# Time mix stage: residual rows of the feed-forward summed by TensorE and copied by ScalarE, high part of the gated rows written by ScalarE, first x in four transfers

### What is the reference?

```python
x = x + wkv(time_decay, time_first, layernorm(x), ctx_2048)     # B, T, C = 8, 256, 512
x2 = layernorm(x).reshape(-1, 512)
shared = x2 @ sw1.T * square(relu(x2 @ swg.T)) @ sw2.T           # hidden width 256
xl = x2 @ Wdown.T                                                # latent, width 128
probas = sigmoid(x2 @ Wg.T)                                      # 16 experts, top 8 chosen
... 16 experts over xl, weighted by the gates ...
x = x + shared + acc @ Wup.T
... second layer: attention with decay, and a second mixture of experts ...
```

### What does the change do?

The rows of the shared feed-forward of groups 0 to 2 get x added on TensorE: a product of the identity with the x tile is the last one accumulated into the bank, and ScalarE copies the bank over x, behind the normed rows of the following group. VectorE's `add_rows` is left for group 3 alone. ScalarE writes the high part of the hidden rows, between `squares` and `keys`; VectorE does both gating products, then the first add of y, then the two low parts. The first group of x comes in four transfers, each with its own semaphore, and the first statistics wait tile by tile.

```diff
--- before.py
+++ after.py
@@ -128,7 +128,7 @@
     LOGIT, LOGIT_T, LATENT, HIDDEN, ROWS = 0, 1, 2, 3, 7
     FILLS = 11
     ACT_READS = [LOGIT, LOGIT_T, LATENT, HIDDEN, HIDDEN + 2]
-    DVE_READS = [HIDDEN + 1, HIDDEN + 3, ROWS, ROWS + 1, ROWS + 2, ROWS + 3]
+    DVE_READS = [HIDDEN + 1, HIDDEN + 3]
     HALVES = 2
 
     with ExitStack() as ctx:
@@ -177,7 +177,7 @@
         prob_sum = sb("prob_sum", [P, NT])
         gate_t = xn[0][0:E0]
         relu2 = sb("shared_relu2", [P, HJ, GW])
-        hid = sb("shared_hid", [P, GW])
+        hid = sb("shared_hid", [P, HJ, GW])
         hidp = mem.pair("shared_hidp", [P, HJ, GW])
         turn_bank = [mem.bank(f"turn{i}") for i in range(2)]
         y_bank = [mem.bank(f"y{i}") for i in range(2)]
@@ -186,6 +186,7 @@
         norm_bank = turn_bank + y_bank
 
         x_loaded, ctx_loaded = sem("x_loaded"), sem("ctx_loaded")
+        first_loaded = [sem(f"first_x_loaded{i}") for i in range(GT)]
         small_loaded, w_loaded = sem("small_loaded"), [sem("w_loaded_even"), sem("w_loaded_odd")]
         w_hi_ready, w_lo_ready = sem("w_hi_ready"), sem("w_lo_ready")
         set_dve, set_pool, set_act = sem("set_by_dve"), sem("set_by_pool"), sem("set_by_act")
@@ -199,7 +200,8 @@
         y_ready, y_turned, y_added = sem("y_ready"), sem("y_turned"), sem("y_added")
         hi_ready, lo_ready = sem("xnt_hi_ready"), sem("xnt_lo_ready")
         filled, read_act, read_dve = sem("filled"), sem("read_by_act"), sem("read_by_dve")
-        relu2_ready, hidden_ready = sem("relu2_ready"), sem("hidden_ready")
+        relu2_ready, hidden_hi, hidden_ready = sem("relu2_ready"), sem("hidden_hi"), sem("hidden_ready")
+        rows_read = sem("rows_read")
         gate_ready, gate_turned, gate_t_ready = sem("gate_ready"), sem("gate_turned"), sem("gate_t_ready")
         gate_stored = sem("gate_stored")
         dve_moe, dve_gates = sem("dve_moe_steps"), sem("dve_gates_steps")
@@ -239,14 +241,16 @@
             def load_ctx(g):
                 sp.dma_start(ctx_t[:, :, :], ctx_in[:, :, g * GW:(g + 1) * GW]).then_inc(ctx_loaded, 16)
 
-            for g in range(NG):
+            for i in range(GT):
+                sp.dma_start(kept.x[:, i, :], x_in[:, i, :]).then_inc(first_loaded[i], 16)
+            for loaded in first_loaded:
+                sp.wait_ge(loaded, 16)
+            load_ctx(0)
+            sp.wait_ge(ctx_loaded, 16)
+            for g in range(1, NG):
                 sp.dma_start(kept.x[:, g * GT:(g + 1) * GT, :], x_in[:, g * GT:(g + 1) * GT, :]
                              ).then_inc(x_loaded, 16)
-                if g == 0:
-                    sp.wait_ge(x_loaded, 16)
-                    load_ctx(0)
-                    sp.wait_ge(ctx_loaded, 16)
-                sp.wait_ge(x_loaded, 16 * g + 16)
+                sp.wait_ge(x_loaded, 16 * g)
             for g in range(1, NG):
                 sp.wait_ge(v_read, g)
                 load_ctx(g)
@@ -354,6 +358,16 @@
                 act.wait_ge(read_act, act_read(g, HIDDEN + 2 * j))
                 act.activation(relu2[:, j], relu2[:, j], ACT.Square).then_inc(relu2_ready, 1)
 
+            def hidden_high(g):
+                for j in range(HJ):
+                    act.wait_ge(read_dve, dve_read(g, HIDDEN + 2 * j + 1))
+                    act.activation(hidp[0][:, j], hid[:, j], ACT.Copy).then_inc(hidden_hi, 1)
+
+            def rows_with_x(g):
+                for i in range(GT):
+                    act.wait_ge(filled, g * FILLS + ROWS + i + 1)
+                    act.activation(kept.x[:, g * GT + i, :], out_bank[(ROWS + i) % 4][:, :], ACT.Copy).then_inc(rows_read, 1)
+
             def turned_gates():
                 for n in range(NG):
                     act.wait_ge(gate_turned, n + 1)
@@ -383,14 +397,18 @@
                 if g > 0:
                     squares(g - 1, 0)
                     squares(g - 1, 1)
+                    hidden_high(g - 1)
                 if g + 1 < NG:
                     keys(g + 1)
                 normed_rows(g, 1)
+                if g > 0:
+                    rows_with_x(g - 1)
             second_norm(NG - 1)
             logit(NG - 1)
             turned_logit_and_latent(NG - 1)
             squares(NG - 1, 0)
             squares(NG - 1, 1)
+            hidden_high(NG - 1)
             turned_gates()
 
         @block.vector
@@ -413,11 +431,13 @@
                 dve.wait_ge(set_dve, 5 + KD)
 
             def statistics(g, which):
-                if which == 0:
-                    dve.wait_ge(x_loaded, g * 16 + 16)
-                else:
+                if which == 1:
                     dve.wait_ge(y_added, g * KD + KD)
-                for i in range(GT):
+                elif g > 0:
+                    dve.wait_ge(x_loaded, g * 16)
+                for i in range(GT):
+                    if which == 0 and g == 0:
+                        dve.wait_ge(first_loaded[i], 16)
                     dve.bn_stats(stats[:, which, i, :], kept.x[:, g * GT + i, :]).then_inc(stats_ready[which], 1)
                 for i in range(GT):
                     dve.wait_ge(stats_ready[which], g * GT + i + 1)
@@ -521,21 +541,23 @@
                 dve.tensor_tensor(cut[:, rows, :], cut[:, rows, :], prob_sum[:, rows].unsqueeze(2).to_broadcast([P, n, E0]),
                                   ALU.mult).then_inc(gate_ready, 1)
 
-            def hidden(g, j):
-                dve.wait_ge(relu2_ready, g * HJ + j + 1)
-                dve.wait_ge(filled, g * FILLS + HIDDEN + 2 * j + 2)
-                dve.tensor_tensor(hid[:, :], out_bank[(HIDDEN + 2 * j + 1) % 4][:, :], relu2[:, j],
-                                  ALU.mult).then_inc(read_dve, 1)
-                dve.wait_ge(read_dve, dve_read(g, HIDDEN + 2 * j + 1))
-                on(dve.tensor_copy(hidp[0][:, j], hid[:, :]))
-                dve.tensor_tensor(hidp[1][:, j], hid[:, :], whole(hidp[0][:, j]), ALU.subtract).then_inc(hidden_ready, 1)
-                dve.wait_ge(hidden_ready, g * HJ + j + 1)
+            def hidden(g):
+                for j in range(HJ):
+                    dve.wait_ge(relu2_ready, g * HJ + j + 1)
+                    dve.wait_ge(filled, g * FILLS + HIDDEN + 2 * j + 2)
+                    dve.tensor_tensor(hid[:, j], out_bank[(HIDDEN + 2 * j + 1) % 4][:, :], relu2[:, j],
+                                      ALU.mult).then_inc(read_dve, 1)
+
+            def hidden_low(g):
+                for j in range(HJ):
+                    dve.wait_ge(hidden_hi, g * HJ + j + 1)
+                    dve.tensor_tensor(hidp[1][:, j], hid[:, j], whole(hidp[0][:, j]), ALU.subtract).then_inc(hidden_ready, 1)
 
             def add_rows(g):
                 for i in range(GT):
                     dve.wait_ge(filled, g * FILLS + ROWS + i + 1)
                     dve.tensor_tensor(kept.x[:, g * GT + i, :], kept.x[:, g * GT + i, :],
-                                      out_bank[(ROWS + i) % 4][:, :], ALU.add).then_inc(read_dve, 1)
+                                      out_bank[(ROWS + i) % 4][:, :], ALU.add).then_inc(rows_read, 1)
 
             statistics(0, 0)
             set_up()
@@ -554,18 +576,18 @@
                 quotient(g, 0)
                 quotient(g, 1)
                 if g > 0:
-                    hidden(g - 1, 0)
-                    hidden(g - 1, 1)
-                for c in range(KD):
+                    hidden(g - 1)
+                add(g, 0)
+                if g > 0:
+                    hidden_low(g - 1)
+                for c in range(1, KD):
                     add(g, c)
                 statistics(g, 1)
-                if g > 0:
-                    add_rows(g - 1)
             split_rows(NG - 1)
             gates_of(0, NG - 2)
             gates_of(NG - 1, NG - 1)
-            hidden(NG - 1, 0)
-            hidden(NG - 1, 1)
+            hidden(NG - 1)
+            hidden_low(NG - 1)
             add_rows(NG - 1)
 
         @block.tensor
@@ -611,15 +633,15 @@
             def logits_and_latent(g):
                 pe.wait_ge(w_lo_ready, KD)
                 pe.wait_ge(lo_ready, g * GT + GT)
-                wait_count(pe, read_dve, g * len(DVE_READS) - 2)
+                wait_count(pe, rows_read, (g - 1) * GT + 2)
                 from_norm(g, 0, C_ROUTE)
                 pe.wait_ge(read_act, act_read(g, LOGIT))
-                wait_count(pe, read_dve, g * len(DVE_READS) - 1)
+                wait_count(pe, rows_read, (g - 1) * GT + 3)
                 for i in range(GT):
                     done = pe.transpose(out_bank[1][:, i * E0:(i + 1) * E0], logit_t[:, i * P:(i + 1) * P],
                                         kept.ident[0:E0, 0:E0])
                 done.then_inc(filled, 1)
-                wait_count(pe, read_dve, g * len(DVE_READS))
+                wait_count(pe, rows_read, (g - 1) * GT + 4)
                 from_norm(g, 2, C_DOWN)
 
             def hidden(g, j):
@@ -648,7 +670,11 @@
                             pe.wait_ge(hidden_ready, g * HJ + j + 1)
```

(6 more changed lines are left out.)

### What does the profiler show before the change?

How to read it: one execution, slowest core, us unless ns; L and a number is a source line. 1 busy time by engine, 2 the same in 40 slices (tenths; PEclk the granted TensorE clock), 3 DMA queues, 4 the chain that set the end, 5 groups by cost and what they waited for, 6 DMA issues and landing times. The chain is left out here.

```text
span 1091.6 us, 15047 instructions
## 1 busy us (share of the span) xinstructions
PE 917.8 (84%) x4446; PEld 724.3 (66%) x4447; DVE 725.9 (67%) x1233; ACT 482.0 (44%) x855; POOL 388.3 (36%) x332
## 2 busy tenths in 40 slices
PE   1148768889999999996698789689699999999998
PEld 1137546667877878774477667578577777777686
DVE  5978988647777777775744277587668455545457
ACT  3425343257888878786233455243742100000011
POOL 4522100027877877775200000020600222222175
PEclk9968889899999999999599899979899999999999
DMA  6210100031221212211100110110312676774377
GB/s 216 84 39 0 39 1 1 0 112 59 101 106 53 106 61 97 106 53 46 61 0 1 55 53 38 62 57 1 127 40 95 212 243 212 246 251 133 107 224 249
DMA packets 37256, 102.17 MB, mean 94 GB/s; under 512 B 5136, under 2 KB 6160, under 8 KB 34640
## 3 DMA queue, kind: packets, MB, share of 16 engines
q1 hardware_dynamic: 22832, 66.76, 17.3%
q0 software_dynamic: 6320, 20.71, 6.5%
q10 hardware_dynamic: 8064, 14.21, 3.6%
HBM read 80.82 MB, written 20.84 MB: 93 GB/s over the span
## 5 line engine op out<-in xcount | busy, mean ns | idle before, releaser
L764 POOL TENSOR_TENSOR expert_hid<-expert_prod,expert_gates 128x512 f32<-128x512 f32 x128 | 212.8, 1668 | 65.8 <-DVE expert_prod L842 64.3
L842 DVE TENSOR_TENSOR expert_prod<-up,expert_relu 128x512 f32<-128x512 f32 x128 | 88.0, 687 | 72.7 <-ACT expert_relu L802 72.7
L1728 POOL DMA_INDIRECT slot_rows<-xn_scratch,slot_token x47 | 45.0, 958 | 182.4 <-PE turn L2135 134.6
L797 ACT ACTIVATE expert_relu<-gate 128x512 f32<-128x512 f32 x128 | 76.5, 598 | 48.9 <-PE gate L61 48.2
L833 DVE TENSOR_TENSOR expert_hidp_lo<-expert_hid,expert_hidp_hi 128x512 fp32r<-128x512 f32 x128 | 96.0, 751 | 0.1
L1788 ACT ACTIVATE slot_mid_t<-up 128x256 f32<-128x256 f32 x47 | 18.0, 383 | 168.6 <-PE up L2148 168.6
L2158 PE MATMUL row<-w_ring,slot_mid_t 128*128 x188 | 88.3, 593 | 0.0
L790 ACT ACTIVATE expert_hidp_hi<-expert_hid 128x512 fp32r<-128x512 f32 x128 | 80.2, 627 | 3.8 <-POOL expert_hid L764 1.9
L802 ACT ACTIVATE expert_relu<-expert_relu 128x512 f32<-128x512 f32 x128 | 79.7, 623 | 0.1
L1982 DVE COPY slot_y<-row 128x512 f32<-128x512 f32 x47 | 32.5, 691 | 42.2 <-PE row L2158 42.2
L59 PE MATMUL gate<-latent_p_hi,expert_w_hi 128*128 128x512 f32 x128 | 52.1, 407 | 9.8 <-DVE expert_prod L842 6.4
(11 more groups left out here) (360 smaller groups left out, 2463.7 us busy)
## 6 DMA issues: line engine op xcount, KB each, us to landing
expert_gates<-gate_scratch SPq DMA_DIRECT2D x16, 1024.0 KB, 5.3
y_scratch<-slot_y ACTq DMA_DIRECT2D x47, 256.0 KB
w_ring<-in_wrt_up SPq DMA_DIRECT2D x16, 512.0 KB, 3.9
w_ring<-in_wrt_down SPq DMA_DIRECT2D x16, 512.0 KB, 5.6
expert_raw<-in_experts SPq DMA_DIRECT2D x16, 384.0 KB, 3.1
x_rows<-in_x SPq DMA_DIRECT2D x4, 1024.0 KB, 5.4
ctx_t<-in_ctx_t SPq DMA_DIRECT2D x4, 1024.0 KB, 5.2
ctx_raw<-in_ctx_t SPq DMA_DIRECT2D x4, 1024.0 KB, 4.8
```

The lines of the kernel that those rows point to most:

```text
L764: pool.tensor_tensor(hid[:, m % 4], prod[:, m % 2], gates[:, i, g * GW:(g + 1) * GW], ALU.mult).then_inc(hid_ready, 1)
L797: act.activation(relu[:, m % 2], gate_bank[m % 2][:, :], ACT.Relu).then_inc(relu_done, 1)
L842: dve.tensor_tensor(prod[:, m % 2], up_bank[m % 2][:, :], relu2[:, m % 2], ALU.mult).then_inc(prod_ready, 1)
L1728: pool.indirect_dma_start(rows[:, s % 2, :], None, kept.xn_dram, bass.IndirectOffsetOnAxis(slot_token[:, s:s + 1], 0)).then_inc(fetched[s ...
```

### How fast was the old version?

| what | value |
| --- | --- |
| median of three runs | 1096.36 us |
| profiled execution, its own time | 1093.28 us |
| its span in the trace | 1091.6 us |
| the stage that changes | about 0 to 229 us of the span |
| VectorE busy in 20 to 200 us, slices of 20 us | 19.89, 18.01, 15.07, 17.78, 18.12, 18.10, 17.88, 17.14, 16.51 |
| TensorE busy in the same slices | 0.00, 5.88, 9.36, 16.98, 12.74, 19.32, 12.68, 16.61, 13.69 |
| ScalarE busy in the same slices | 3.37, 10.07, 5.78, 13.61, 4.89, 10.68, 8.52, 7.87, 6.09 |
| first statistics on VectorE (4 tiles, 2.47 us) start at | 6.39 us |
| multiplying values by keys (L434) starts, g = 1, 2, 3 | 59.52, 109.11, 153.62 us |
| one copy of hidden rows to the high part on VectorE (L530), x8 | 426 ns |
| one copy of a bank by ScalarE (L349), x4 | 597 ns |
| last add of rows to x (L537) of the stage starts at | 228.19 us |

### What was expected?

The prediction took VectorE to bound the stage, busy 16.5 to 19.9 of every 20 us from 20 to 200 us except while group 1 fills. Its terms, 4.4 - 0.5 + 1.5 + 1.0 = 6.4 us, gave 1090.0 us, range 1085.0 to 1093.8.

### Did it help?

New time over old: 1.0082, so slower.

The changed kernel takes 1106.14 us (median of 5 executions, 1103.15 to 1107.00) against 1096.70 us (median of 5) before: ratio 1.0082, 95% interval 1.0069 to 1.0095. By the medians it is 9.4 us slower.

The account below looks back on a forecast made before the run.

Parts of the forecast that it names:

- VectorE arrives at 156.6 and finds the high part at about 157.8: Split of rows at g = 1 and 2: of 3.5 us removed, some 2.2 us is kept, twice, 4.4 us.
- The 3.5 us out of VectorE's order: Four adds of rows with their waits, between second statistics and next group's values, removed at g = 1, 2 and 3.
- VectorE's two copies of hidden rows: Two copies of 0.43 us a group removed; worth nothing at g = 1 and 2, where later adds wait for TensorE.
- The identity products: Four f32 products added to TensorE per group, 0.94 us each, 3.8 us a group, pushing back the second norm's transposes.
- At g = 3, 0.5 us lost: Last group, without slack: transposes start 2.5 us later, partly paid for by VectorE's 0.9 us of copies; 0.5 us lost.
- The first statistics tile by tile, 1.5 us gained.: Kernel start: three of four statistics run while x lands, instead of waiting 4.5 us for all of x; 1.5 us gained.
- The clock: Last group: with less TensorE idle before the logits, products may escape half clock; 1 us counted of a possible 5.3.
- a slower outcome of 1099 us: Identity products at half clock, 1.9 us each, start logits 2 to 4 us later; chance of slower 0.05.

### Why was the prediction wrong?

The forecast was 1090.0 us, 6.4 us faster; the changed kernel took 1106.14 us, 9.4 us slower than the 1096.70 us before it.

**The main cause.** Taking VectorE's adds of rows away put its product of values and keys and its scan right behind the statistics of the second norm, at the moment when GpSimd computes that norm's scale. GpSimd's two operations on 128 x 4 elements then took 2.18 and 4.18 us instead of 0.23 us each. VectorE had started 0.17 and 0.25 us ahead of them, and they ended within 0.1 us of its product and scan. From VectorE's last row of the statistics to the first normed row it was 8.3 us (157.42 to 165.75) instead of 2.4 us (149.82 to 152.24), and VectorE then stood idle 6.83 us for the high part of the normed rows in each of two groups. Making VectorE wait for the scale first, and changing nothing else, gave 1095.58 us against 1106.14 us. Moving the adds behind the scan in the kernel before, with the same work on every engine, brought the 2.18 and 4.18 us there too; that kernel took 1097.94 us against 1096.18 us, which is not clear of the noise.

**How the loss of a group divides.** From the start of VectorE's product to the split of the rows (its low parts, for which it needs the high part) it took 13.42 us instead of 6.53 us. Of the 6.89 us more, 4.96 us came with the order of VectorE's work alone, and 1.93 us are ScalarE's four copies of a bank over x, which stand between the normed rows and the high part. Against this stands the product's start, about 3.2 us sooner after the split before it, so the two groups lost 3.6 and 3.8 us net.

The Trainium skill has a rule for this, in "SBUF — State Buffer", section "Who interferes with whom": a VectorE instruction with two SBUF inputs contends with a GpSimd instruction that reads SBUF, and the later one blocks for the whole instruction. By that rule the adds of rows, with one input in PSUM, leave GpSimd alone, and the product and the scan do not. The traces agree: 0.23 us beside the former, 2.18 and 4.18 us beside the latter.

**The step that failed: "VectorE arrives at 156.6 and finds the high part at about 157.8", so that of 3.5 us 2.2 us a group is kept.** It kept the start of the normed rows where it was and moved only TensorE and VectorE. In the trace after, the normed rows start at 165.75 us and the high part at 170.49 us, and each of the two groups lost 3.6 and 3.8 us net instead of gaining 2.2 us. The trace of before showed this at group 0, where no adds stand behind the statistics:

```profile
59.52 2.26 DVE L434 TENSOR_TENSOR wkv_num<-wkv_den,ctx_t 128x2048 f32<-128x2048 f32 x1
61.70 4.42 DVE L439 TENSOR_TENSOR_SCAN wkv_den_state<-wkv_decays,wkv_den 128x2048 f32<-128x2048 f32 x1
71.00 1.29 DVE L489 TENSOR_TENSOR xnt_lo<-turn,xnt_hi 128x512 fp32r<-128x512 f32 x2 [4.89 <-ACT xnt_hi L337]
```

```profile
59.69 2.18 POOL L271 TENSOR_SCALAR vareps<-meanvar 128x4 f32<-128x4 f32 x1 [9.51 <-DVE meanvar L424]
61.95 4.18 POOL L273 TENSOR_SCALAR minus_mean<-meanvar 128x4 f32<-128x4 f32 x1
```

A group without the work to be removed was the measurement of what its removal does.

**The 3.5 us out of VectorE's order were right as a term.** The product of values and keys starts 2.7 us after the second statistics start, where it was 6.2 us, at groups 1 and 2. The gain was spent in the wait behind. VectorE's two copies of hidden rows were counted as worth nothing there, and from the split to the next statistics nothing was gained (0.3 and 0.4 us were lost).

**The identity products were sized well (0.94 us forecast, 1.03 us measured), but they were not what VectorE waited for at groups 1 and 2.** At group 1 they end at 115.91 us, and the normed rows come only from 117.50 us. The copies, which the sum put at nothing without a reason, are what costs on this side: 2.02 us between the normed rows and the high part. They lengthen VectorE's wait from the 4.89 us of group 0 to 6.83 us. With the scale early, both the identity products and the copies stayed hidden at groups 1 and 2: the high part started at 157.84 us, and VectorE wanted it at 159.64 us.

**"At g = 3, 0.5 us lost", since transposes start 2.5 us later and VectorE's copies pay part.** Right in its mechanism and nearly in its size. The rows of group 3 are split 0.7 us later than those of group 2 by the two traces (10.97 to 11.66); the transposes start 5.4 us after the statistics end instead of 3.0 us, 2.4 us later.

**"The first statistics tile by tile, 1.5 us gained."** Wrong in sign. The four tiles of x landed later than the one transfer: the statistics started at 3.49, 5.91, 8.88 and 10.35 us, where the single transfer let all four run from 6.39 us, and the first product of values and keys came 2.2 us later. With one transfer again the changed kernel took 1103.61 us.

**The clock.** The forecast gave 1 us for TensorE's clock holding, because its idle time ahead of the logits would shrink. Of the logits of the last group, the stretch of 5.6 us before ran at a granted clock of 0.50 (1.2 GHz), and that of 3.2 us after at 1.00 (2.4 GHz). TensorE had been idle 2.4 us ahead of them before and 2.8 us after, so a shorter idle time is not the reason here; what is stays open. From the split of group 3's rows to the last add 2.4 us came back (11.66 to 9.29), more than counted and far less than was lost. VectorE's wait of 2.7 us for the guesses stayed as it was.

**A term that nobody forecast.** At group 0 of the kernel after, two sets of TensorE's transposes took 1.94 and 1.92 us instead of 1.20 and 1.04 us, and the second statistics came 1.4 us later for it. What set their pace is open.

**The range.** It stopped at 1093.8 us, though the forecast named a slower outcome of 1099 us; that one was built on TensorE's clock, and no rival looked at GpSimd, whose chain every term at groups 1 and 2 leaned on.

### What carries over to other kernels?

Work taken out of an engine's order brings its next work forward, and that work may hold another engine at a worse moment: before counting the time as gained, look at what short chain runs beside the work that goes (here a scale of 128 x 4 elements on GpSimd) and at what will run beside it instead. A group, a first turn or a last turn where the work is already missing is the best estimate of that, and the trace of the kernel before has it. Where a short chain feeds the critical path, a wait that lets it finish can be worth more than it costs: 2.1 us of idle VectorE in each of two groups brought the low parts 4.7 us sooner in each, and the kernel from 1106.14 to 1095.58 us.

### What did the runs show of the hardware that was not expected?

- GpSimd operations on 128 x 4 f32 elements from SBUF took 0.23 us beside VectorE's adds from PSUM (the kernel before) and with VectorE waiting (the kernel with the added wait). They took 2.18 us beside a VectorE product of 2.26 us and 4.18 us beside a scan of 4.42 us, both with two SBUF inputs: at group 0 in all six traces, and at groups 1 and 2 in the four kernels where the product follows the statistics at once.
- It goes the other way too. In the kernel before, VectorE's scan of 4.42 us took 5.79 us at group 0, beside GpSimd's operations on 128 x 656 elements, and an operation on 128 x 8 elements took 1.46 us there and 0.14 us at group 3.
- Four transfers of 256 KB to the first x ended later than one of 1,024 KB: the last tile's statistics started at 10.35 us (8.95 us in the kernel with the added wait), against 6.39 us. The weights' loads ran beside both; which of the two delayed the tiles was not tried.
- Two sets of eight transposes at group 0 took 1.20 and 1.04 us in three traces and 1.94 and about 1.9 us in three others, at a granted clock that the profile gives as 1.00 in all. It moved the second statistics by 1.4 us. One of the slow ones had x in one transfer, so the four transfers are not its cause; what is stays open.
